# Relation messages of a graph network added into two copies of the node table in place of four

### What is the reference?

```python
def _L2_gnn_ref(x, bases, comps, alpha, edge_index, edge_type):
    n = x.shape[0]                              # 12500
    row, col = (edge_index[0], edge_index[1])   # src, dst; edges are sorted by dst
    ...
    deg_inv = jnp.where(deg > 0, jax.lax.rsqrt(jnp.maximum(deg, 1.0)), 0.0)
    norm = deg_inv[row] * deg_inv[col]
    h_j = x[col]
    c_e = comps[edge_type]                      # 4 coefficients for each edge
    hj_b = c_e[:, :, None] * h_j[:, None, :]
    msg = jnp.einsum('ebd,bdf->ef', hj_b, bases)
    msg = msg * alpha[edge_type] * norm[:, None]
    return jax.ops.segment_sum(msg, row, num_segments=n)
...
h = jnp.maximum(_layernorm(x, axis=-1), 0.0)
x = x + _L2_gnn_ref(h, L2_gnn_bases, L2_gnn_comps, L2_gnn_alpha, edge_index, edge_type_50)
```

### What does the change do?

The number of tables goes from four to two. Column j adds into table j % 2. Columns 0 and 1 wait for columns 2 and 3 of the group before, columns 2 and 3 for columns 0 and 1 of their own group. Clearing and summing the tables follow `COPIES`.

```diff
-COPIES = 4
+COPIES = 2
...
                 for j in range(J):
-                    pool.wait_ge(landed[j], (r * U + s) * 16 + 32)
+                    if j < COPIES:
+                        pool.wait_ge(landed[j + J - COPIES], (r * U + s) * 16 + 32)
+                    else:
+                        pool.wait_ge(landed[j - COPIES], (r * U + s) * 16 + 48)
                     pool.nop(nofuse=True)
-                    pool.indirect_dma_start(t["scat"][j], bass.IndirectOffsetOnAxis(ap=idx[:, k, j:j + 1], axis=0),
+                    pool.indirect_dma_start(t["scat"][j % COPIES], bass.IndirectOffsetOnAxis(ap=idx[:, k, j:j + 1], axis=0),
                                             out[:, k, j, :], None, compute_op=ALU.add).then_inc(landed[j], 16)
```

### Where does the old version spend its time?

One profiled execution on the slowest core, in us unless ns is written; L12 is line 12 of the kernel. 1 busy time (PEld: TensorE's weight loads), 2 busy tenths in 40 slices (PEclk: granted clock), 3 DMA queues, 4 the chain that ended last, 5 costly groups with the idle time before them and its releaser, 6 DMA issues. The chain is left out here.

```text
span 11947.7 us, 156266 instructions
## 1 busy us (share of the span) xinstructions
PE 7893.7 (66%) x36696; PEld 5881.2 (49%) x36696; DVE 5120.1 (43%) x12311; ACT 1858.5 (16%) x5050; POOL 7084.8 (59%) x6298
## 2 busy tenths in 40 slices
PE   0566766665666666679888888883146666666652
PEld 0455555553333333347777777772135544554441
DVE  4344444445666666652222222224234444444456
ACT  1011111111111111122222222220111100100110
POOL 0666666665666666658888888883045555555510
PEclk6555555555555555557777777775555555555555
DMA  3311111111222222224444444444322222222211
GB/s 106 137 56 55 56 57 56 56 56 51 63 63 63 63 63 63 63 64 56 56 55 56 55 55 56 55 56 95 92 60 61 61 58 59 62 60 59 59 48 33
DMA packets 827718, 746.50 MB, mean 62 GB/s; under 512 B 136613, under 2 KB 722957, under 8 KB 827516
## 3 DMA queue, kind: packets, MB, share of 16 engines
q0 software_dynamic: 376576, 415.18, 19.2%
q1 hardware_dynamic: 388028, 278.79, 7.7%
q10 hardware_dynamic: 62912, 50.63, 1.3%
HBM read 518.76 MB, written 225.30 MB: 62 GB/s over the span
## 5 line engine op out<-in xcount | busy, mean ns | idle before, releaser
L1427 POOL DMA_INDIRECT scat<-msg_out,msg_idx x1568 | 2418.8, 1543 | 492.8 <-issue 406.4
L1976 POOL DMA_INDIRECT soft_rows<-proj,soft_slot x1568 | 1492.3, 952 | 1715.8 <-DVE soft_x L2138 694.3
L715 POOL DMA_INDIRECT L_rows<-H,L_slot x1568 | 1608.4, 1026 | 1084.8 <-ACT L_slot L726 633.7
L975 POOL DMA_INDIRECT L_rows<-H,L_slot x1568 | 1550.1, 989 | 913.2 <-issue 499.4
L1519 PE MATMUL msg_ps_msg<-msg_hb,msg_lhs 128*128 128x128 f32 x6272 | 1600.7, 436 | 1.3 <-DVE msg_lhs L1492 1.3
L1519 PEld LDWEIGHTS msg_ps_msg<-msg_hb,msg_lhs 128*128 128x128 f32 x6272 | 1493.1, 328 | 188.4 <-issue 186.5
L1492 DVE SCALAR_TENSOR_TENSOR msg_lhs<-msg_dst_sp,msg_node,msg_ps_c 128x512 f32<-128x512 f32 x784 | 551.0, 744 | 2030.6 <-ACT msg_dst_sp L1447 2001.9
L854 PE MATMUL L_sum<-L_onehot,L_rows 128*128 128x64 f32 x3136 | 705.5, 395 | 198.2 <-issue 109.8
L2096 PE MATMUL soft_ps_sum<-soft_onehot,soft_x 128*128 128x64 f32 x3136 | 769.2, 426 | 65.9 <-DVE soft_x L2180 37.9
L1179 PEld LDWEIGHTS L_sum<-L_onehot,L_rows 128*128 128x128 f32 x3136 | 697.9, 327 | 173.5 <-issue 173.1
L854 PEld LDWEIGHTS L_sum<-L_onehot,L_rows 128*128 128x128 f32 x3136 | 647.4, 303 | 258.4 <-issue 225.6
(11 more groups left out here) (366 smaller groups left out, 10956.8 us busy)
## 6 DMA issues: line engine op xcount, KB each, us to landing
L_rows<-H,L_slot POOLq DMA_INDIRECT x3136
msg_hb<-HB SPq DMA_DIRECT2D x392, 128.0 KB
soft_at_in<-in_edge_attr_dram SPq DMA_DIRECT2D x391, 128.0 KB
scat<-L_zeros SPq DMA_DIRECT2D x64, 408.0 KB
rel_parts<-scat SPq DMA_DIRECT2D x200, 128.0 KB, 2.6
HB<-L_prod ACTq DMA_DIRECT2D x49, 512.0 KB
scat<-msg_out,msg_idx POOLq DMA_INDIRECT x1568
soft_rows<-proj,soft_slot POOLq DMA_INDIRECT x1568
```

Source lines behind the costliest of these rows:

```text
L715: pool.indirect_dma_start(rows[:, k, j, :], None, t["H0"], bass.IndirectOffsetOnAxis(ap=slot[:, k, j:j + 1], axis=0)).then_inc(gathered[k] ...
L975: pool.indirect_dma_start(rows[:, k, j, :], None, t["H1"], bass.IndirectOffsetOnAxis(ap=slot[:, k, j:j + 1], axis=0)).then_inc(gathered[k] ...
L1427: pool.indirect_dma_start(t["scat"][j], bass.IndirectOffsetOnAxis(ap=idx[:, k, j:j + 1], axis=0), out[:, k, j, :], None, compute_op=ALU.ad ...
L1976: pool.indirect_dma_start(rows[:, s % SC, j, :], None, t["proj"], bass.IndirectOffsetOnAxis(ap=slot[:, s, j:j + 1], axis=0)).then_inc(gath ...
```

### How fast was the old version?

| | |
|---|---|
| time, median of 3 runs | 11976.22 us (11939.49 to 11983.76) |
| profiled execution, its own time | 11949.41 us |
| profiled execution, span | 11947.7 us |
| busy: PE, DVE, ACT, POOL | 66%, 43%, 16%, 59% of the span |
| relation stage, scatters first to last | 5310.5 to 8205.8 us |
| POOL in the stretch 5310 to 8213 us | 2418.79 us busy of 2903 us, 1568 scatters |
| stage that sums the tables | 8213 to 8445 us |

### Faster or slower?

The kernel now needs 3.1% more time.

With two tables the kernel takes 12327.79 us (median of 8 runs, 12299.79 to 12347.62) against 11958.29 us (11935.0 to 11983.76). The ratio is 1.0308 (1.0292 to 1.0325): slower by 3.1%, about 370 us, and 8 us above the range that was forecast.

What follows compares the result with a forecast made beforehand. GpSimd's scatters, one every 1.85 us, were taken to set the relation stage's pace. 11,976 + 210 (longer waits) - 60 (merge and clearing savings) gave about 12,126 us, shaded to 12,110 us; range 11,900 to 12,320 us.

Steps and rivals of the forecast that it cites:

- GpSimd sets the pace of the relation stage: Relation stage: 1568 GpSimd scatters, one every 1.85 us, make 2,900 us; ScalarE, VectorE and TensorE are only fed by this.
- Landing about 3.2 us, restart of a blocked GpSimd 0.76 us: Scatters waiting two places back: landing near 3.2 us plus 0.76 us restart gives 3.97 us, against 3.70 us of distance.
- 0.27 us more for each of 784 pairs, 210 us: Relation stage's scatters: each pair takes 0.27 us longer through the nearer wait, and 784 pairs add 210 us.
- The merge of two tables saves about 50 us: Merge of the copies: reading two tables in place of four saves about 50 us over 25 turns.
- The two terms: Merge, per turn: 1.1 us of loads on the path and 0.9 us of the reduction go.
- Half of the clearing stores saves 10 us: Clearing of the tables: half of 64 stores (74.85 us of issue) go; little waits for them, so 10 us saved.
- Landing may shorten when scatters lie further apart: Scatter landings in the relation stage: possible shortening, for which the forecast was shaded from about 12,126 to 12,110 us.
- The rival: GpSimd's wait is met 3.39 us on, landing already there; pace stays 1.85 us, 11,915 us; faster by over 0.5%: 0.2.

### Why was the prediction right in kind and too small?

**The main cause.** The kernel became slower by 3.1% because each scatter now waits for the landing of the scatter two places earlier, and a landing and a restart of GpSimd (the time from the landing that it waits for to the start of its next scatter) together last longer than two scatters take to issue. In the trace before, two scatters took 3.70 us; with the change they take 4.23 us, and 784 times 0.535 us are 420 us; the shorter merge gives back 55 us. About two of the three per cent come from the undisturbed landing and restart, and about one from two loads that delay the landing of one column in four. It is the wait, not the tables: with four tables and only the wait drawn nearer the kernel took 1.041 of the time before (1.039 to 1.043). It is a threshold: with four tables and the wait three places back, 5.54 us, the ratio was 0.9999 (0.9986 to 1.0012).

**Step by step.**

- *GpSimd sets the pace of the relation stage, and its distance is what matters.* Right. Its busy time is unchanged (2418.7 us); its idle time ahead of the scatters rose from 492.8 to 912.2 us, and the time of the stage with it.
- *Landing about 3.2 us, restart of a blocked GpSimd 0.76 us, hence 3.97 us for two scatters.* Right for the scatters that wait for columns 2 and 3. With four tables and the wait for the scatter just before, the trace gave 3.31 us from start to landing, 0.75 us of restart and 4.07 us from start to start, in the median. In the changed kernel columns 2 and 3 land in 3.24 and 3.25 us, and columns 0 and 1, which wait for them, start 4.02 and 4.07 us after them.
- *0.27 us more for each of 784 pairs, 210 us.* This is the step that failed, by its size: it measured 0.535 us and 420 us. It took the one landing that it had read, that of a group's last column (3.37 and 3.47 us seen from ScalarE), for all four, and put what other DMAs do to a landing at nothing. In the changed kernel column 0 lands late, 3.66 us in the mean where its records are complete. Column 2, which waits for it, has 4.44 us, and column 3, which runs close behind column 2, has 4.39 us. With 4.05 us everywhere the loss would be 0.35 x 784 = 275 us; the 0.37 us more of columns 2 and 3, 392 times, are the other 145 us.
- *What was left out.* SyncE issues two loads for each group (128 KB and 17 KB) while the first two scatters are under way. With both taken out of the loop all four columns have 4.11 to 4.12 us and the ratio falls from 1.031 to 1.021. With the larger one cut to 16 KB it stays at 1.032, and 0.27 us of the delay of columns 2 and 3 are left where the whole load, beside the same kernel before, gave 0.39 us: the bytes are at most a part of it. In the trace before the loads were issued about when column 1's scatter started, and there that column landed late: 3.48 us in the mean (331 scatters with complete records) against 3.24 and 3.26 us for columns 2 and 3. A wait over 7.39 us never met it.
- *The merge of two tables saves about 50 us.* Right in the sum: its loads went from 228.9 to 173.5 us, 55 us less, and one turn from 9.08 to 7.00 us. The two terms were off against each other, which is luck: in the turns shown the reduction lost 1.19 us (1.88 to 0.69), not 0.9, and the time from the first load to the start of the reduction behind the loads 0.88 us (4.08 to 3.20), not 1.1.
- *Half of the clearing stores saves 10 us.* Not seen: the first scatter started 7.5 us later, at 5318.0 us. The stores went from 64 to 32, but a saving of 10 us is smaller than the spread of the runs (11935 to 11984 us before), so whether there was one stays open.
- *Landing may shorten when scatters lie further apart.* Wrong. Column 2 lands in 3.24 us before and after, and with never more than one scatter under way, 4.1 us apart, a landing takes 3.31 us, where on the same chip it takes 3.32 us with scatters 1.85 us apart.
- *The rival, that GpSimd meets the wait only when its last scatter is issued, and the pace stays.* It fell: the gap ahead of column 0 is 0.58 us in the median and that ahead of column 2 0.92 us, where both were 0.30.

The Trainium skill ("Perfetto Trace Analysis", section "DMA Instruction — SWDGE (GPSIMD)") says that the end of such an instruction in the profile is the end of writing descriptors, and not of moving data. The traces here agree: the instruction ends 1.54 us after its start, and the landing comes 3.2 to 3.3 us after its start. This is why a busy GpSimd row tells nothing of how near a wait may come.

What part of the 0.75 us is the wake from the semaphore and what part the empty instruction behind the wait was not tried, and stays open.

### What carries over to other kernels?

Before a chain of DMAs shares fewer buffers, compare the distance of the new wait in time with landing plus restart: here 3.3 + 0.75 us against 3.70 us cost 2% without the loads and 3% with them, while 5.54 us cost nothing. A landing read from one place of the loop holds for that place alone; look at what other queues issue while each scatter is under way, since slack hides their delays until a wait comes near. Three tables would leave the wait three scatters away and the merge shorter than with four; no run here tried them.

### What did the runs show of the hardware?

A small DMA from another queue can delay the landing of an accumulating scatter by up to about a microsecond. In the kernel with two tables and small loads the latest landing of column 0 was 4.49 us, where without loads the latest was 3.48 us and the mean 3.30 us. The delay goes with the moment of issue: where the load of 17 KB was issued 1.1 to 1.3 us after the scatter, following one of 16 KB, the next scatter into that table started 4.85 us after it; where it was issued 1.6 us after it or later, 4.13 us. The trace before, whose pace no landing changes, shows the same: column 1 landed after 3.39 us where the load of 17 KB was issued 0.4 to 0.8 us after its start (236 scatters with complete records) and after 3.81 us where it was issued 1.1 to 1.3 us after it (50 scatters). The moment was sorted and not set, so that it is the cause was not shown. Taking both loads away made the delay vanish, and taking the load of 17 KB away left 0.14 us of the 0.37 us by which columns 2 and 3 are later than columns 0 and 1. Where in the DMA path the scatter is held up was not measured. The Trainium skill ("DMA: Bandwidth & Descriptors", section "SWDGE vs HWDGE vs iDMA") says that each DMA engine has several internal queues, and takes turns between those fed by GpSimd and those fed by other engines; the scatters and the loads do stand on different queues in the profile, but no run here shows this turn-taking itself.
